# Sorted expert rows in regions that two experts share, placed in two halves of the tokens

**Profile.** One profiled execution on the slowest core, in us unless ns is written; L12 is line 12 of the kernel. 1 busy time (PEld: TensorE's weight loads), 2 busy tenths in 40 slices (PEclk: granted clock), 3 DMA queues, 4 the chain that ended last, 5 costly groups with the idle time before them and its releaser, 6 DMA issues.

```text
span 590.5 us, 8438 instructions
## 1 busy us (share of the span) xinstructions
PE 385.7 (65%) x2424; PEld 261.2 (44%) x2424; DVE 410.8 (70%) x904; ACT 338.7 (57%) x617; POOL 270.9 (46%) x394
## 2 busy tenths in 40 slices
PE   0967458788878877888767796800100079999970
PEld 0743136555444444554433335700000068888860
DVE  4895737799999999999999245577920005676671
ACT  0343134598898898888878356535100057777740
POOL 7453013244454454444401024653277405777774
PEclk9989656588899899888988799765555579999995
DMA  9460201345555555545540000000021274777700
GB/s 208 26 150 1 54 19 41 82 123 123 121 123 123 124 122 123 123 123 124 141 102 17 0 1 0 2 0 1 10 81 55 84 222 114 198 196 185 205 19 0
DMA packets 70665, 52.61 MB, mean 89 GB/s; under 512 B 17667, under 2 KB 62215, under 8 KB 70620
## 3 DMA queue, kind: packets, MB, share of 16 engines
q1 hardware_dynamic: 64502, 47.60, 33.5%
q0 software_dynamic: 2560, 4.27, 2.1%
q10 hardware_dynamic: 3558, 0.20, 0.4%
HBM read 36.02 MB, written 17.07 MB: 90 GB/s over the span
## 4 chain that ended last, share of the span: by engine, by line
DVE 38%; PE 30%; POOL 11%; issue 11%; ACT 4%; DMA 3%; ACTq 1%; SPq 1%; POOLq 0%; DVEq 0%
DVE mxs L1553 10%; DVE big L1653 9%; PE ps L1393 7%; PE ps L1404 6%; DVE big L1625 6%; POOL sorted_rows L720 5%; PE ps L1064 2%; DVE gb L1467 2%; PE ps L1209 1%; PE ps L1222 1%; PE ps L1315 1%; POOL arena L689 1%; DVE proj L1783 1%; PE ps L1235 1%; POOL late_s L677 1%
## 5 line engine op out<-in xcount | busy, mean ns | idle before, releaser
L1625 DVE SCALAR_TENSOR_TENSOR big<-big,ps 128x1024 f32<-128x1024 f32 x64 | 74.6, 1215 | 15.1 <-ACT big L840 15.1
L1653 DVE SCALAR_TENSOR_TENSOR big<-big,ps 128x1024 f32<-128x1024 f32 x64 | 76.2, 1213 | 5.7 <-PE ps L1222 5.5
L1553 DVE TENSOR_REDUCE mxs<-ps 128x4 f32<-128x1024 f32 x64 | 76.4, 1216 | 1.9 <-PE ps L1094 1.8
L844 ACT ACTIVATE big<-big 128x1024 f32<-128x1024 f32 x64 | 66.1, 1052 | 7.7 <-DVE big L1653 7.4
L1919 DVE TENSOR_SCALAR arena<-ps,x_all 128x128 f32<-128x128 f32 x48 | 14.6, 347 | 79.4 <-PE ps L1413 78.2
L1209 PE MATMUL ps<-proj 128*128 128x256 f16 x256 | 45.8, 313 | 34.0 <-DVE mxs L1553 22.2
L840 ACT ACTIVATE big<-ps 128x1024 f32<-128x1024 f32 x64 | 63.5, 1014 | 3.0 <-PE ps L1209 2.5
L741 POOL DMA_INDIRECT out_dram<-arena,fidx x48 | 48.9, 1020 | 18.5 <-issue 18.2
L985 ACT ACTIVATE x_all<-x_all 128x128 f32<-128x128 f32 x48 | 16.7, 397 | 63.3 <-DMA x_all<-sorted_rows 63.3
L651 POOL CAST mtok<-mxs 128x8 bf16<-128x8 f32 x32 | 6.0, 189 | 101.8 <-DVE mxs L1553 101.8
L1393 PE MATMUL ps<-arena,big 128*128 128x256 f32 x192 | 47.3, 391 | 4.2 <-ACT arena L990 4.2
(11 more groups left out here) (290 smaller groups left out, 901.2 us busy)
## 6 DMA issues: line engine op xcount, KB each, us to landing
big<-in_L_ffn_w_dram SPq DMA_DIRECT2D x48, 256.0 KB, 3.3
qk_parts<-proj SPq DMA_DIRECT2D x16, 384.0 KB, 2.9
arena<-qk_parts SPq DMA_DIRECT2D x32, 192.0 KB, 3.4
arena<-qk_parts SPq DMA_DIRECT2D x32, 128.0 KB, 4.0
sorted_rows<-zrow SPq DMA_DIRECT2D x16, 198.0 KB, 3.0
x_all<-sorted_rows SPq DMA_DIRECT2D x24, 132.0 KB, 2.2
proj<-u_parts SPq DMA_DIRECT2D x48, 64.0 KB
x_all<-in_L_attn_x_dram SPq DMA_DIRECT2D x4, 512.0 KB, 6.4
```

What stands on the lines that cost most here:

```text
L844: nc.scalar.activation(W[par1][:, n, :], W[par1][:, n, :], ACT.Exp).then_inc(p_ready, 1)
L1553: nc.vector.tensor_reduce(mxs[:, b1 % 2, :, 2 * n:2 * n + 2], src, AX_X, ALU.max, negate=True).then_inc(unit_free, 1)
L1625: nc.vector.scalar_tensor_tensor(W[par][:, n, :], W[par][:, n, :], 10.0, f, ALU.add, ALU.mult).then_inc(unit_free, 1)
L1653: nc.vector.scalar_tensor_tensor(W[par][:, n, :], W[par][:, n, :], 0.05, slot_of("log", b, n), ALU.mult, ALU.add).then_inc(unit_free, 1)
```

**Timings so far.**

| quantity | value |
|---|---|
| median of 3 runs | 587.76 us (585.2 to 589.01) |
| the profiled execution's own time | 592.25 us |
| span of its trace | 590.5 us |
| PE busy | 385.7 us (65%) |
| DVE busy | 410.8 us (70%) |
| ACT busy | 338.7 us (57%) |
| POOL busy | 270.9 us (46%) |

**Task.**

```python
# x: (16, 256, 128); w1: (8, 128, 512); w2: (8, 512, 128)
x = x + layernorm(attention_block(layernorm(x)))
...
t = layernorm(x)                        # 4096 rows
logits = t @ gate_w                     # 8 experts
probs = softmax(logits)
idx = argmax(probs)
w = probs[idx]                          # weight of the best expert
for e in range(8):
    h = gelu(t @ w1[e] + b1[e])
    y = h @ w2[e] + b2[e]
    out += where(idx == e, w, 0) * y
x = x + layernorm(out)
```

**Modification.** Two experts now share a region of 17 blocks of 256 rows in the sorted table: one grows upward from its first row, the other downward from its last. A token's row no longer depends on the total counts, so the places of the first 16 tiles are computed from their own counts, and those of the other 16 are carried on from them. Each half has its own choice of expert, matmuls, places, weights and stores. The table has 69 blocks instead of 24, and a row 133 numbers instead of 132. The first eight tiles are by definition the first block of each expert, the other 15 are found from the counts, which makes 23; the weights of the first six are loaded once the attention is done. Four further DMAs fill the rest of the table with zeros. The squares of `t` move from GpSimd to ScalarE with their sums accumulated there, in place of sums on VectorE; scale and shift of `t` become one instruction per tile on VectorE, and the mean is folded into two columns of the row.

```diff
-    NS = NT * P // TS + NE
-    ROW = C + 4
+    XS = (NT * P - NE) // TS
+    NS = XS + NE
+    RB = NT * P // TS + 1
+    NBLK = RB * NE // 2 + 1
+    ROW = C + 5
...
-            zv = xs_d.rearrange("(q p r) n -> q p r n", q=NB, p=P)
-
-            def zeros(i):
-                sp.dma_start(zv[i], zrow[:, :].unsqueeze(1).to_broadcast([P, NS * TS // P // NB, ROW])).then_inc(z_stored, 16)
+            zv = xs_d.rearrange("(p r) n -> p r n", p=P)
+            z_at = [0]
+
+            def zeros(n):
+                lo = z_at[0]
+                z_at[0] += n
+                sp.dma_start(zv[:, lo:lo + n, :], zrow[:, :].unsqueeze(1).to_broadcast([P, n, ROW])).then_inc(z_stored, 16)
...
-                zeros(b)
+                zeros(ZA)
...
+            left = NBLK * RS - z_at[0]
+            for i in range(4):
+                zeros(left * (i + 1) // 4 - left * i // 4)
+            sp.wait_ge(h_done, NB + 1)
+
+            def weights_in(j, e):
+                sp.dma_start(fw1[j], ew1[e].rearrange("e c f -> (e c) f")).then_inc(f_w[j], 16)
+                sp.dma_start(fw2[j], ew2[e].rearrange("e (c p) n -> p (e c) n", p=P)).then_inc(f_w[j], 16)
+
+            def rows_in(j, blk):
+                sp.dma_start(frow[j], xs_d.rearrange("(s t p) n -> s p t n", p=P, t=RS)[blk].rearrange(
+                    "s p t n -> p (s t) n")).then_inc(f_rows[j], 16)
+
+            for j in range(DEPTH):
+                weights_in(j, slice(j, j + 1))
+            sp.wait_ge(scat, 16 * NT)
+            for j in range(DEPTH):
+                blk = RB * (j // 2) + (RB - 1) * (j % 2)
+                rows_in(j, slice(blk, blk + 1))
             sp.wait_ge(rsem["x"], 1)
 
             def tile_in(i, j):
                 s = DEPTH * i + j
-                e = sp.value_load(exp_i[0:1, s:s + 1] if isinstance(s, int) else exp_i[0:1, bass.ds(s, 1)],
-                                  min_val=0, max_val=NE - 1)
-                if exists(i - 1, j):
-                    sp.wait_ge(fs["y_ps"], s - DEPTH + 1)
-                sp.dma_start(fw1[j], ew1[bass.ds(e, 1)].rearrange("e c f -> (e c) f")).then_inc(f_w[j], 16)
-                sp.dma_start(fw2[j], ew2[bass.ds(e, 1)].rearrange("e (c p) n -> p (e c) n", p=P)).then_inc(f_w[j], 16)
-                if exists(i - 1, j):
-                    sp.wait_ge(fs["res"], s - DEPTH + 1)
-                elif j == 0:
-                    sp.wait_ge(scat, 16 * NT)
-                sp.dma_start(frow[j], xs_d.rearrange("(s t p) n -> s p t n", p=P, t=RS)[bass.ds(s, 1)].rearrange(
-                    "s p t n -> p (s t) n")).then_inc(f_rows[j], 16)
-
-            for j in range(DEPTH):
-                tile_in(0, j)
-            with sp.Fori(1, NS // DEPTH) as i:
+                e, blk = (sp.value_load(exp_i[0:1, k, s:s + 1] if isinstance(s, int) else
+                                        exp_i[0:1, k, bass.ds(s, 1)], min_val=0, max_val=m) for k, m in ((0, NE - 1), (1, NBLK - 1)))
+                sp.wait_ge(fs["y_ps"], s - DEPTH + 1)
+                weights_in(j, bass.ds(e, 1))
+                sp.wait_ge(fs["res"], s - DEPTH + 1)
+                rows_in(j, bass.ds(blk, 1))
+
+            with sp.Fori(1, ROUNDS - 1) as i:
                 i = sp.snap(i)
                 for j in range(DEPTH):
                     tile_in(i, j)
+            for j in range(REST):
+                tile_in(ROUNDS - 1, j)
             for j in range(DEPTH):
-                sp.wait_ge(f_out[j], 16 * RS * NS // DEPTH)
+                sp.wait_ge(f_out[j], 16 * RS * (ROUNDS if j < REST else ROUNDS - 1))
...
-            def square_t(g):
-                pool.wait_ge(step["t"], 2 * g + 2)
-                if g >= 2:
-                    pool.wait_ge(step["red"], g - 1)
-                nc.gpsimd.tensor_tensor(tsq[g % 2].rearrange("p (t c) -> p t c", t=GT), t_of(g), t_of(g), ALU.mult).then_inc(step["tsq"], 1)
...
             std_y(0)
             std_y(1)
-            for g in range(GH - 1):
-                square_t(g)
             root(T(2, 0), T(3, 0), step["vb"], step["rb"], 1)
-            square_t(GH - 1)
-            square_t(GH)
             root(T(4, 0), T(5, 0), step["vc"], step["rc"], 1)
-            add_shift(0)
-            square_t(GH + 1)
-            add_shift(1)
-            square_t(GH + 2)
-            add_shift(2)
             root(T(2, 1), T(3, 1), step["vb"], step["rb"], 2)
-            square_t(GH + 3)
-            add_shift(3)
             root(T(4, 1), T(5, 1), step["vc"], step["rc"], 2)
-            for h in range(NH):
-                root(T(6, h), T(7, h), step["vd"], step["rd"], h + 1)
-
-            pool.wait_ge(rsem["i"], 1)
-            pool.wait_ge(step["xr"], NH)
-            pool.wait_ge(step["ids"], 2)
-            pool.wait_ge(z_stored, 16 * NB)
-            for t in range(NT):
-                nc.gpsimd.indirect_dma_start(xs_d, bass.IndirectOffsetOnAxis(ap=sl_i[:, t:t + 1], axis=0),
-                                             srow[:, t, 0:ROW], None).then_inc(scat, 16)
+            root(T(6, 0), T(7, 0), step["vd"], step["rd"], 1)
+
+            def scatter(h, lo, hi):
+                pool.wait_ge(rsem["i"], h + 1)
+                pool.wait_ge(step["xr"], h + 1)
+                for t in range(h * TH + lo, h * TH + hi):
+                    nc.gpsimd.indirect_dma_start(xs_d, bass.IndirectOffsetOnAxis(ap=sl_i[:, t:t + 1], axis=0),
+                                                 srow[:, t, 0:ROW], None).then_inc(scat, 16)
+
+            pool.wait_ge(z_stored, 16 * (NB + 4))
+            scatter(0, 0, GT)
+            root(T(6, 1), T(7, 1), step["vd"], step["rd"], 2)
+            scatter(0, GT, TH)
+            scatter(1, 0, TH)
...
-            def scale_t(g):
-                act.wait_ge(step["nm"], g // GH + 1)
+            def square_t(g):
+                act.wait_ge(step["t"], 2 * g + 2)
+                if g:
+                    act.wait_ge(step["tsq"], g)
                 for i in range(GT):
                     t = g * GT + i
-                    a1 = nc.scalar.activation(t_of(g)[:, i, :], t_of(g)[:, i, :], ACT.Identity, bias=tl[:, 11, t:t + 1],
-                                              scale=tl[:, 3, t:t + 1])
-                a1.then_inc(step["a1"], 1)
+                    sq = nc.scalar.activation(ysq[0][:, i * P:(i + 1) * P], u_sb[:, t, :], ACT.Square, scale=C ** -0.5, accum_out=tl[:, 9, t:t + 1])
+                sq.then_inc(step["tsq"], 1)
 
             def square_x(g):
                 act.wait_ge(step["x2c"], g + 1)
-                if g >= 2:
-                    act.wait_ge(step["redx"], g - 1)
-                nc.scalar.activation(ysq[g % 2].rearrange("p (t c) -> p t c", t=GT), rows(g, 0, C), ACT.Square).then_inc(step["sqx"], 1)
+                if g:
+                    act.wait_ge(step["sqx"], g)
+                for i in range(GT):
+                    t = g * GT + i
+                    sq = nc.scalar.activation(ysq[1][:, i * P:(i + 1) * P], srow[:, t, 0:C], ACT.Square, scale=C ** -0.5, accum_out=tl[:, 17, t:t + 1])
+                sq.then_inc(step["sqx"], 1)
+
+            def exps(h):
+                act.wait_ge(rsem["e"], h + 1)
+                d = rt[:, 1, h * TH:(h + 1) * TH, :]
+                nc.scalar.activation(d, d, ACT.Exp).then_inc(rsem["s"], 1)
...
-            pe.wait_ge(rsem["p"], 1)
-            m = rt[:, 0, :, :].rearrange("p t e -> p (t e)")
-            nc.tensor.matmul(ps[:, 0, 0:NT * NE], tri[:, :], m, start=True, stop=True)
-            nc.tensor.matmul(ps[:, 1, 0:NT * NE], ones[:, :], m, start=True, stop=True).then_inc(rsem["p"], 1)
+            for h in range(NH):
+                pe.wait_ge(rsem["p"], 2 * h + 1)
+                m = rt[:, 0, h * TH:(h + 1) * TH, :].rearrange("p t e -> p (t e)")
+                nc.tensor.matmul(ps[:, 2 + h, 0:TH * NE], ones[:, :], m, start=True, stop=True)
+                nc.tensor.matmul(ps[:, 2 + h, TH * NE:2 * TH * NE], tri_m[:, :], m, start=True, stop=True).then_inc(rsem["p"], 1)
...
-            def sum_t(g):
-                dve.wait_ge(step["tsq"], g + 1)
-                nc.vector.tensor_reduce(tl[:, 9, g * GT:(g + 1) * GT], tsq[g % 2].rearrange("p (t c) -> p t c", t=GT), AX_X, ALU.add).then_inc(step["red"], 1)
-
...
             def add_shift(g):
-                dve.wait_ge(step["a1"], g + 1)
-                nc.vector.tensor_tensor(t_of(g), t_of(g), be2c_bc[:, :].unsqueeze(1).to_broadcast([P, GT, C]), ALU.add).then_inc(step["ab"], 1)
+                dve.wait_ge(step["rb"], g // GH + 1)
+                for i in range(GT):
+                    t = g * GT + i
+                    s1 = nc.vector.scalar_tensor_tensor(u_sb[:, t, :], u_sb[:, t, :], tl[:, 3, t:t + 1], be2c_bc[:, :], ALU.mult, ALU.add)
+                s1.then_inc(step["s1"], 1)
...
-            def sum_x(g):
-                dve.wait_ge(step["sqx"], g + 1)
-                nc.vector.tensor_reduce(tl[:, 17, g * GT:(g + 1) * GT], ysq[g % 2].rearrange("p (t c) -> p t c", t=GT), AX_X, ALU.add).then_inc(step["redx"], 1)
-
...
```

(158 more changed lines are left out.)

105 lines of the change are left out of this document (39 added, 66 removed).

**Predicted.** The prediction took VectorE's routing, GpSimd's 32 stores and the first tile's load as the bounding serial chain, then TensorE's pace. Last store 17 us earlier plus 3.9 us for one tile less made 21 us: 567 us, range 559 to 577.

**Outcome.** New time over old: 0.956, so faster.

| | before | after |
|---|---|---|
| median | 588.38 us (4 runs, 585.2 to 590.08) | 564.6 us (4 runs, 557.74 to 566.52) |
| profiled execution, and its span | 592.25 us, 590.5 us | 564.39 us, 562.3 us |
| PE, DVE, ACT, POOL busy | 385.7, 410.8, 338.7, 270.9 us | 370.2, 405.7, 340.4, 257.7 us |

The ratio after to before is 0.956, with a 95% interval of 0.946 to 0.966; it leaves out the slowest run of after (566.52 us), which lies over 1.5% above the fastest, while the medians use all runs. By the medians the gain is 23.8 us. The two spans differ by 28.2 us; the profiled execution of before was itself 3.9 us above the median.

The account below looks back on a forecast made before the run.

Parts of the forecast that it names:

- one serial chain: Between attention and experts: VectorE's routing, GpSimd's 32 indirect stores, then the first sorted tile's load set the end; 17 us gained.
- TensorE is idle between the attention and the experts: Between the attention part and the expert part: TensorE is idle, and one serial chain sets the end.
- The root of the second half starts at 411 us: GpSimd's square root for the second half: starts at 411 us instead of 419.13, with 28 stores behind it.
- A store takes 1.235 us: GpSimd's indirect stores of rows: 38.28 / 31 = 1.235 us each, so 34.6 us for the 28 behind the root.
- Weights that wait in SBUF give almost nothing, as TensorE never starves: First expert tiles: weights already waiting in SBUF give almost nothing, since TensorE never starves there.
- One tile less gives 3.9 us: Expert part: TensorE sets the pace at one tile every 3.90 us, so one tile less gives 3.9 us.
- The zero fill, three times as large, ends before the stores begin: Zero fill of the sorted table: grows about threefold, but ends before the stores begin.
- The way to the slower side, stores of 2.1 us: GpSimd's 28 stores take 2.1 us each, ending near 473 us; kernel about 591 us; chance 0.02 slower by over 1%.

**Why the prediction was right, and where it missed.**

The forecast was 567 us with a range of 559 to 577; the kernel took 564.6 us. It said that VectorE's routing and behind it GpSimd's 32 indirect stores of rows form one serial chain, so that what counts is when the last store starts. That held: the main cause of the gain is that the last store starts 19.9 us earlier, counted from VectorE's first product of the second sum in the norms (105.80 us before, 85.95 after). The runs divide it. With only the norm steps changed the stretch took 94.22 us, 11.6 less; the routing and the stores in two halves bring the other 8.3 us. Putting the squares of t back on GpSimd and their sums back on VectorE, in the kernel with the changed norms, cost 6.3 of the 11.6 us again, and holding back all stores of the changed kernel until both halves were placed cost 8.8 us in the stretch and 8.1 us of time by the medians. The same code differed by over 1 us in this stretch between traces, so each part is uncertain by about that. So the placing in halves, which is the visible idea of the change, is worth somewhat less than half of the earlier stores; the new norm steps, of which the squares moved from GpSimd to ScalarE are the larger part, are worth more.

Point by point:

- *TensorE is idle between the attention and the experts.* That was read too widely. In the kernel before it was still busy for 23.7 of the 27 us from 330 to 357 us. It did little (2.07 us of work) only from 398 to 432 us, where the routing and the first stores lie, and then nothing until the first tile. The chain that the forecast built on lies there, so nothing of the sum hangs on this.
- *The root of the second half starts at 411 us.* It started at 405.72, 5.3 us earlier. Of this, 2.8 us lie ahead of VectorE's first product of the second sum and are not shown to come from the change; from that product on the root moved by 10.6 us instead of 8.1. VectorE's waits for GpSimd's squares of t (12.2 us) and the reductions of these squares (5.5 us) went, as the prediction said; the eight reductions of the squares of x (5.1 us of VectorE), which it did not name, went too.
- *A store takes 1.235 us.* This was a misreading: the row at 464.58 us was the 31st store, not the last; the last started at 465.84. The interval before was 38.28 / 30 = 1.276 us. In the changed kernel the 28 stores started between 408.85 and 443.20 us, 34.35 / 27 = 1.272 us each. The 28 stores so took 1.0 us more than the 34.6 forecast. The last store moved by 22.6 us instead of 17: 5.3 us more by the earlier root, 1.3 us more because the stores before had ended later than the misread row said, and 1.0 us less by the price of the 28 stores.
- *Weights that wait in SBUF give almost nothing, as TensorE never starves.* This step failed. TensorE did starve at the very start. In the kernel before it turned the rows of tile 0 at 471.03 us and then stood 3.6 us, because ScalarE, in its program order, takes the rows of tile 1 before it copies the turned rows of tile 0, and the load of tile 1's rows was issued behind that tile's weights (timelines of TensorE and ScalarE):

```profile
471.03 0.69 PE L1383 MATMUL ps<-ident,x_all 128*128 128x128 f32 x2 [52.69 <-ACT x_all L985]
474.23 0.69 ACT L985 ACTIVATE x_all<-x_all 128x128 f32<-128x128 f32 x2 [3.25 <-DMA x_all<-sorted_rows]
475.32 3.75 PE L1393 MATMUL ps<-arena,big 128*128 128x256 f32 x8 [3.60 <-ACT arena L990]
```

  The time from the last store to the first expert product fell from 9.48 to 6.79 us. With the weights of tiles 1 to 5 issued late again it was 8.50 us, so 1.7 of the 2.7 us come from the early weights; the other 1.0 us go with what that run left changed, such as loads that need no register reads and were issued 1.5 us apart instead of 2.1. That run's whole time moved by less than the noise.
- *One tile less gives 3.9 us.* The mechanism held: tiles follow each other every 3.89 us, before and after. With a 24th tile added to the changed kernel the tiles took 4.4 us longer and the kernel 3.1 us by the medians. But before to after the tiles shrank by only 2.7 us, the size that this term missed: in after, three intervals were longer than the rest (5.02, 4.33 and 4.07 us), in before one of 4.10 us. In the longest ScalarE waited 2.67 us for a load of rows. Four of the other five traces with the new norm steps have such an interval of 4.33 us or more, the one trace of the kernel before has none; whether this comes from the change or is chance is open.
- *The zero fill, three times as large, ends before the stores begin.* It did: no store waited for it, and from 370 us on the DMA share of the changed kernel reads 0.00, 29 us before its first store. From 330 to 345 and from 345 to 357 us it reads 1.26 and 1.23, fill and early weights together, against 0.00 before, yet the stretch of the norms up to the second half's variance took no longer (29.2 to 30.6 us in four traces with the large fill and early or late weights, 30.4 us in the kernel that had only the new norm steps).
- *The way to the slower side, stores of 2.1 us,* did not come. Beside busy VectorE and ScalarE the first four stores started 4.37 / 3 = 1.46 us apart, and the later ones 1.27. But the first intervals are the longest in every trace: in the kernel before, the first four stores started 1.40 us apart, so at most 0.06 us a store is left for what was new. The Trainium skill, "SBUF — State Buffer", section "Who interferes with whom", says that DMA issued from GpSimd can be held up while VectorE holds the port pair they share. Little of it is seen here: in the kernel before, VectorE was busy for 5.45 of the 6 us from 426 to 432 us, and from the fourth store on the interval was 1.26 or 1.27 us all the same. That the port costs anything no run here shows.

The sum forecast 21 us; the medians say 23.8, the spans of the two profiled executions 28.2. By its steps the forecast was too small: the root came 5.3 us earlier, the misread row hid 1.3 us and the first product gained another 2.7, against 1.0 us more for the stores and 1.2 us less for the tile. That it lies closer to the medians is in part luck: the profiled execution of before took 3.9 us more than its median.

**What to carry to other kernels.**

When work in halves hides a serial tail behind the compute ahead of it, look at what orders the tail: here one square root placed after four stores decides by the program's order when the other 28 can start, though 12 of them do not need it. That root moved forward by 10.6 us, counted from the same product of the norms, and the stretch from it to the last store shrank by 9.2 us, so bringing it forward was worth as much as the overlap itself. Where to put it among the stores was not tried: GpSimd stood idle for 1.47 us ahead of it, longer than the 1.27 us of a store. A row of a serial list is easily taken for its last; count the instructions between two starts before dividing. A stretch that differs by 1 us between traces of the same code cannot carry a finer split. And "the engine never starves" has to be asked of the first item too: preloaded data can help through another engine's program order even when the steady state has room.

**What the runs showed of the hardware.**

ScalarE's cost of a per-partition operand can be read directly. The same scaling of 128x128 rows, before (page, costliest groups: busy us, mean ns of one):

```profile
L985 ACT ACTIVATE x_all<-x_all 128x128 f32<-128x128 f32 x48 | 16.7, 397 | 63.3 <-DMA x_all<-sorted_rows 63.3
```

and after, with a bias column beside the scale column:

```profile
L1021 ACT ACTIVATE x_all<-x_all 128x128 f32<-128x128 f32 x46 | 20.2, 489 | 55.1 <-DMA x_all<-sorted_rows 54.8
```

It is 92 ns more. The Trainium skill, "ScalarE: Activation LUTs", section "What ACT_TABLE_LOAD costs", states about 93 ns for each such operand; the traces agree (489 - 397 = 92 ns).

An indirect store of 128 rows on GpSimd follows the one before it after 1.27 us (0.96 busy, 0.30 between), in a table of 24 or of 69 blocks and with 132 or 133 numbers a row: 1.275 us over 31 intervals before, 1.272 over 27 after. The first interval of a series is longer (1.63 us from the first to the second store before, 1.70 after). GpSimd's power of 128x16 numbers took 2.90 to 2.96 us in every trace, over twice as long as a store of 128 rows. Its square of 128x512 numbers took 1.04 us in the kernel before.
